# Where the context's keys and values of layer 1's second attention are made

## The chip, the cores and the metric

The kernel runs on one core of one Trainium2 chip. The metric is the device time of one execution in microseconds (us). A core has a matrix engine (TensorE, in the rows PE for its products and PEld for its weight loads), VectorE (DVE), ScalarE (ACT), GpSimd (POOL) and SyncE (SP), which here only issues DMAs. The engines run their own instruction streams and wait for each other by semaphores. TensorE has two clock levels, 1.2 and 2.4 GHz; the profile gives the granted one as a share of full speed (0.50 or 1.00, or a mean of both).

## The reference

A batch of 2 sequences of 256 tokens with 128 channels (`x`) passes four layers. Each layer adds an attention sublayer and a feed-forward sublayer to `x`, gated by `tanh` of a scalar, each on the plain layernorm of `x`. A context of 2 x 512 rows with 64 channels (`ctx_512`) goes into the attention of each layer. The two sublayers that matter here:

- Layer 0's feed-forward is a gated linear unit in simulated 4-bit floats: `down(silu(gate(x)) * up(x))`, where the inputs and weights of all three products are first rounded, in blocks of 16 numbers with an 8-bit scale for each block. The hidden tensor has 512 tokens by 512 numbers.
- Layer 1's attention sublayer is two attentions in a row, each with 16 heads of 32 numbers, scores by `softmax`, an output product, a layernorm and a small GELU network. The first is of the tokens on themselves, and keeps only later keys. The second has queries from the tokens and keys and values from the layernorm of the context:

```
yn = _ln(ctx, lny_g, lny_b)
k = einsum('btc,hcd->bhtd', yn, wk)
v = einsum('btc,hcd->bhtd', yn, wv)
```

Neither `yn` nor `k` nor `v` depends on `x`.

## The kernel before

The 512 tokens lie as 4 tiles of 128 rows (`NT`), the 1024 context rows as 8 tiles. All weights are packed by sublayer; each sublayer's pack is loaded while the sublayer before it works, in two SBUF regions that take turns (`weights_even`, `weights_odd`). `begin(n)` is the SP code that waits for pack n and issues the load of pack n + 1, in the first layernorm block of each sublayer.

The order of work is written out by hand. The program is a list of blocks (`together`): within a block each engine has its own stream, and a block ends when every engine has finished its stream. Three helpers make nearly all blocks:

- `products(items, ...)`: a list of matrix products. Item n goes to PSUM bank n mod 8, and is copied out by ScalarE or VectorE as the item says. TensorE waits for a bank from the ninth item on. `vector_first` is work that VectorE does ahead of its copies, `meanwhile` work for POOL.
- `layernorm(...)`: VectorE measures and normalises, ScalarE takes one square root (L317) in between and, where asked, copies the turned result out; TensorE turns it with `transpose`, behind some filler products (`keep_busy`).
- `row_attention(...)`: one whole attention. TensorE makes the scores by query, VectorE takes their maxima (L978), TensorE turns these (L856, the shift), makes the scores by key and adds the shift, ScalarE takes exponentials (L959), POOL adds them up (L943) and, where only later keys count, masks them (L931), and TensorE weighs the values. `vector_first` and `scalar_first` are run ahead of all that on their engines.

In layer 0's feed-forward (`layer0_ffn`), after the quantised input is turned, a block of eight items makes the gate and up products: ScalarE applies Silu to four, VectorE multiplies by the other four. A block of its own then quantises the hidden tensor on VectorE alone, 21 passes that each wait for the one before; TensorE has twelve filler products in that block, released by the third-last pass:

```
pe.wait_ge(dve_step.sem, dve_step.at(dve_step.now - 2))
keep_busy(12)
```

Then TensorE turns the quantised tensor (L1362) and makes the down product.

In layer 1's attention (`layer1_attention`) SP loads the context rows with the first layernorm. They are normalised on VectorE at the head of the first attention (`normalise_context` as `vector_first`, with a square root on ScalarE). Ahead of the second attention a `products` block of two items turns them and applies gain and bias (L1427, L1431), while POOL clears the half of `ctxnT` that has no channels. `rows32` then makes the operands of the second attention in one block of twenty items: 4 of queries, 8 of keys, 8 of values, copied out by ScalarE and VectorE in turn (L1020).

Of the kernel before, what the change touches and what calls it, by code (L numbers as in the profile page):

```python
# [22 lines left out]
P = 128  # L23
B = 2
# [66 lines left out]
def flamingo(nc, dram, stop_after=None):  # L91
    with ExitStack() as ctx:
# [156 lines left out]
        def products(items, meanwhile=None, vector_first=None):  # L249
# [11 lines left out]
            with together() as block:  # L261
# [13 lines left out]
                @block.scalar  # L275
                def _(act):
                    for n, (who, _, take) in enumerate(items):
                        if who == "act":
                            act.wait_ge(mm_ready.sem, mm_ready.at(n + 1))
                            take(act, ps[:, n % NBANK, :]).then_inc(*act_freed.up())  # L280
# [465 lines left out]
        def row_attention(D, Lk, qT, kT, value, y, fold, later_only=False, vector_first=None, scalar_first=None):  # L746
# [54 lines left out]
            with together() as block:  # L801
                @block.tensor
                def _(pe):
# [6 lines left out]
                    def scores_by_query(s):  # L810
# [5 lines left out]
                        if rounds == 2:  # L816
                            q0 = b * S + r * P
                            return [(ps[:, s % 3, 0:Lk], qT[rows, g, q0:q0 + P], kT[rows, g, b * Lk:(b + 1) * Lk])]
                        return [(ps[:, s % 3, half(t)], qT[rows, g, b * S + t * P:b * S + (t + 1) * P],
                                 kT[rows, g, b * Lk:(b + 1) * Lk]) for t in range(2)]  # L820

                    def scores_by_key(u):
# [11 lines left out]
                        return [(bank[:, half(k)], kT[rows, g, b * Lk + (2 * r + k) * P:b * Lk + (2 * r + k + 1) * P],  # L834
# [169 lines left out]
        masked = arena[:, 4096:6144].rearrange("p (u a q) -> p u a q", u=8, a=2)  # L1004

        def rows32(Wq, Wk, Wv, srcT, kvT, Lk):

            qT = arena[:, 0:2048].rearrange("p (g t) -> p g t", g=4)
            at = 2048 if Lk == S else 4096
            kT = arena[:, at:at + 4 * B * Lk].rearrange("p (g t) -> p g t", g=4)  # L1010

            def project(bank, W, g, src):

                for j in range(4):
                    last = nc.tensor.matmul(bank[32 * j:32 * j + 32, :], W[:, 4 * g + j:512:NH], src, start=True,
                                            stop=True, tile_position=(0, 32 * j))
                return last
# [287 lines left out]
        def layer0_ffn():  # L1305
            w = weights("L0f")
            layernorm(xn, x, sync=begin(1))
# [676 lines left out]
```

## Time and profile before

| | |
|---|---|
| median of 3 runs | 1045.7 us (1034.93 to 1048.22) |
| the profiled execution's own time | 1049.21 us |
| its span, first to last instruction | 1047.4 us |
| TensorE products | 885.1 us busy, 85% of the span |
| VectorE | 519.4 us, 50% |
| ScalarE | 433.4 us, 41% |
| POOL | 221.9 us, 21% |
| mean granted TensorE clock | 0.926 |

The busy shares are means over a chain of blocks with different limits; a product's end is modelled, so a busy TensorE is not one at its peak. In a row of the time line, the bracket at the end tells how long the engine was idle before it and what released it; PEq is the barrier between two blocks.

### The profile page before, as it was taken

Reading aid. Unit: us, or ns where it says so; the run is one execution under the profiler, and the core shown is the slowest. Engines: PE = TensorE matmul, PEld = TensorE weight load, DVE = VectorE, ACT = ScalarE, POOL = GpSimd, SP = SyncE. Lnnn points to the kernel's source line nnn. Section 1 sums busy time; section 2 is a strip of 40 time slices with the busy share of each in tenths; the row PEclk is TensorE's granted clock in tenths of the full one; section 3 lists DMA queues with packets and bytes.
Section 4 is the critical chain, followed back from the end, with each engine's and each line's share of the span. In section 5 each row is a group of like instructions: output and inputs, shape, how many; then the busy total and the mean of one; then the engine's idle time right before and its main releaser. Section 6 shows DMA issues by size and latency. Waiting matters only on the chain. (4 is left out here: it accounts for less than half of the span.)

```text
span 1047.4 us, 16751 instructions
## 1 busy us (share of the span) xinstructions
PE 885.1 (85%) x6397; PEld 523.4 (50%) x6403; DVE 519.4 (50%) x1259; ACT 433.4 (41%) x658; POOL 221.9 (21%) x291
## 2 busy tenths in 40 slices
PE   5898985357897689986989889999789798799798
PEld 3562443134655346654437356666645476244476
DVE  4686855745522466724522655553256313586322
ACT  3362762022433225543541434443248332177432
POOL 5200000002660018870000035555200400000000
PEclk9998995687878899999899999999899899899899
DMA  5820003050000000000400400000050030420000
GB/s 157 207 57 1 1 1 142 0 211 1 1 1 1 1 0 2 2 1 15 109 1 1 194 1 2 2 1 1 13 146 10 15 79 1 130 97 1 1 1 11
DMA packets 10350, 42.36 MB, mean 40 GB/s; under 512 B 2040, under 2 KB 6008, under 8 KB 8904
## 3 DMA queue, kind: packets, MB, share of 16 engines
q1 hardware_dynamic: 9968, 40.12, 12.3%
q10 hardware_dynamic: 304, 1.18, 0.4%
q8 instruction: 51, 0.84, 0.3%
q14 instruction: 27, 0.22, 0.1%
HBM read 37.10 MB, written 4.19 MB: 39 GB/s over the span
## 5 line engine op out<-in xcount | busy, mean ns | idle before, releaser
L292 PE MATMUL ps<-arena 96*128 96x256 bf16 (+4 forms) x1472 | 254.9, 408 | 7.8 <-PEq L105 3.2
L292 PEld LDWEIGHTS ps<-arena 32*128 32x128 f32 (+2 forms) x1472 | 162.3, 166 | 54.8 <-DVE negmax L705 19.1
L978 DVE TENSOR_REDUCE negmax<-ps 128x1 f32<-128x512 f32 (+1 forms) x160 | 106.3, 687 | 99.5 <-PE ps L292 98.6
L705 DVE TENSOR_REDUCE negmax<-ps 128x1 f32<-128x512 f32 (+1 forms) x192 | 125.8, 686 | 39.4 <-PE ps L292 37.0
L292 PE MATMUL ps<-onesb 128*128 128x512 bf16 x243 | 85.5, 471 | 68.2 <-PEq L105 45.5
L959 ACT ACTIVATE probs<-ps 128x512 f32<-128x512 f32 x140 | 79.9, 597 | 126.9 <-PE ps L292 126.7
L688 ACT ACTIVATE probs<-ps 128x1024 f32<-128x1024 f32 x96 | 97.6, 1019 | 37.7 <-PE ps L292 37.1
L292 PEld LDWEIGHTS ps<-onesb 128*128 128x128 bf16 x243 | 24.1, 111 | 109.8 <-issue 71.6
L292 PE MATMUL ps<-xnT,weights_odd 128*128 128x512 f32 x160 | 73.7, 593 | 2.2 <-PEq L105 1.4
L931 POOL TENSOR_TENSOR arena<-probs,consts 128x256 f32<-128x256 f32 x32 | 20.4, 636 | 230.1 <-ACT probs L959 230.1
L1717 ACT ACTIVATE probs<-ps,weights_odd 128x512 f32<-128x512 f32 x64 | 44.0, 687 | 58.7 <-PE ps L292 58.6
L646 PE MATMUL ps<-probs,big_v 128*32 128x256 f32 x768 | 61.4, 391 | 2.5 <-ACT probs L688 2.0
L292 PEld LDWEIGHTS ps<-weights_odd,probs 128*128 128x128 f32 x512 | 59.2, 192 | 6.0 <-issue 5.7
L1761 DVE SCALAR_TENSOR_TENSOR yT<-ps,prob,yT 128x128 f32<-128x128 f32 x64 | 22.5, 351 | 76.4 <-PE ps L292 76.4
L292 PE MATMUL ps<-shiftT,onesb 32*128 32x512 bf16 (+1 forms) x160 | 59.5, 397 | 0.3 <-ACT probs L959 0.3
L292 PE MATMUL ps<-weights_odd,probs 128*128 128x128 f32 x512 | 59.6, 275 | 0.0
L681 ACT COPY arena<-ps 2x1024 bf16<-2x1024 bf16 x32 | 32.0, 1000 | 58.6 <-PE ps L618 57.8
L943 POOL TENSOR_TENSOR x<-probs 128x256 f32<-128x256 f32 x32 | 23.4, 732 | 148.1 <-ACT probs L959 148.1
L317 ACT ACT_TABLE_LOAD x12 | 15.4, 1283 | 73.9 <-PEq L105 73.9
L943 POOL TENSOR_TENSOR arena<-probs 128x256 f32<-128x256 f32 x52 | 37.2, 724 | 40.4 <-ACT probs L959 40.4
L292 PEld LDWEIGHTS ps<-xnT,weights_odd 128*128 128x128 f32 x160 | 29.5, 191 | 24.3 <-issue 23.9
L292 PE MATMUL ps<-weights_even,yT 128*128 128x128 f32 x208 | 26.7, 289 | 7.1 <-PEq L105 7.1
(266 smaller groups left out, 1279.0 us busy)
## 6 DMA issues: line engine op xcount, KB each, us to landing
weights_odd<-in_w_L1f SPq DMA_DIRECT2D x1, 5120.0 KB, 14.7
weights_odd<-in_w_L2f SPq DMA_DIRECT2D x1, 4954.0 KB, 15.9
weights_odd<-in_w_L3f SPq DMA_DIRECT2D x1, 4180.0 KB, 15.3
weights_even<-in_w_L1x SPq DMA_DIRECT2D x1, 3594.0 KB, 11.7
arena<-q_scratch SPq DMA_DIRECT2D x24, 96.0 KB
arena<-context_q_scratch SPq DMA_DIRECT2D x24, 96.0 KB
context_k_scratch<-yT SPq DMA_DIRECT2D x4, 384.0 KB, 3.6
weights_even<-in_w_L2x SPq DMA_DIRECT2D x1, 1056.0 KB, 8.0
```

The lines of the kernel that those rows point to most:

```text
L292: return nc.tensor.matmul(out, lhsT, rhs, start=start, stop=stop, skip_group_check=skip)
L317: nc.scalar.activation(rstd[:, 0:tiles], rstd[:, 0:tiles], ACT.Sqrt).then_inc(*act_step.up())
L646: last = nc.tensor.matmul(ps[at:at + SLOT, 6, 0:S], st.value(b, kt, h0 + j), probs3[:, u % 3, half(j)], start=kt == 0, stop=kt == nkt - 1, ...
L681: nc.scalar.copy(st.q[0:2, h0:h0 + R, b * S:(b + 1) * S], turned.rearrange("p (j q) -> p j q", q=S)).then_inc(*shift_ready.up())
L688: nc.scalar.activation(probs3[:, n % 3, :], ps[:, i:i + 2, :].rearrange("p a q -> p (a q)"), ACT.Exp, scale=scale).then_inc(*probs_ready.up())
L705: nc.vector.tensor_reduce(negmax[:, chunk % 2, t, j:j + per_bank], ps[:, n % 2, :].rearrange("p (a k) -> p a k", k=Lk), AX, MAX, negate=Tr ...
L931: nc.gpsimd.tensor_tensor(masked[:, u % ring, :, :], diagonal, keep, MUL) \
L943: nc.gpsimd.tensor_tensor(total_, first, second, ADD).then_inc(*folded.up())
L959: nc.scalar.activation(prob(u), ps[:, 3 + u % 3, :], ACT.Exp, scale=scale) \
L978: nc.vector.tensor_reduce(into, scores, AX, MAX, negate=True).then_inc(*reduced.up())
L1717: nc.scalar.activation(hT[:, e % 2, f, :], ps[:, f, :], ACT.Relu, bias=w("b1")[:, n:n + 1]) \
L1761: nc.vector.scalar_tensor_tensor(acc[:, t, :], ps[:, 4 + t, 0:P], prob8[:, t, e:e + 1], acc[:, t, :], MUL, ADD).then_inc(*dve_freed.up())
```

## The change

The keys and values of the context, with the layernorm and the turning that they need, move from layer 1 into layer 0's feed-forward.

- SP issues the load of the context rows behind the load of layer 1's weights, in the first layernorm of the feed-forward.
- VectorE normalises the context at the head of the gate and up block. ScalarE takes that square root ahead of its Silus (`scalar_first`, new in `products`); POOL clears the unused half of `ctxnT` there.
- The block that quantises the hidden tensor is now a `products` block: quantisation on VectorE as `vector_first`, and beside it 18 items on TensorE and ScalarE (`context_operands32`): 2 that turn the context, 8 of keys, 8 of values, all copied out by ScalarE. The twelve filler products are gone. TensorE first waits for layer 1's weights, and its first key product waits until ScalarE has copied both turned halves.
- The block that turned the context ahead of the second attention goes, `normalise_context` goes from the first attention, and `rows32` makes only the 4 query items for the second one.
- Since keys and values now have to last through the first attention, they get other places in SBUF, and `kT` becomes a list of slices: keys in four pieces of the arena, values in the upper half of `big_v` and of `yT`. The context rows lie in `x2` and `x3` while layer 0 runs, and the masked probabilities and four of the second attention's ring buffers have new places.

```diff
-        def products(items, meanwhile=None, vector_first=None):
+        def products(items, meanwhile=None, vector_first=None, scalar_first=None):
...
                 def _(act):
+                    if scalar_first:
+                        scalar_first(act)
...
                 n = u % ring
-                return probs[:, n * BANK:(n + 1) * BANK] if n < 8 else arena[:, n * BANK + 6144:n * BANK + 6656]
+                return probs[:, n * BANK:(n + 1) * BANK] if n < 8 else arena[:, n * BANK + 2048:n * BANK + 2560]
...
-        masked = arena[:, 4096:6144].rearrange("p (u a q) -> p u a q", u=8, a=2)
+        masked = arena[:, 6144:8192].rearrange("p (u a q) -> p u a q", u=8, a=2)
+
+        ctx_rows = x2[:, :, :].rearrange("p t c -> p (t c)").rearrange("p (t c) -> p t c", t=8)
+        ctx_normed = x3[:, :, :].rearrange("p t c -> p (t c)").rearrange("p (t c) -> p t c", t=8)
+        ctxnT = y[:, 0:2, :].rearrange("p a t -> p (a t)")
+
+        def project(bank, W, g, src):
+
+            for j in range(4):
+                last = nc.tensor.matmul(bank[32 * j:32 * j + 32, :], W[:, 4 * g + j:512:NH], src, start=True,
+                                        stop=True, tile_position=(0, 32 * j))
+            return last
+
+        context_keys = [arena[:, 4096:5120], arena[:, 5120:6144], arena[:, 10240:11264], arena[:, 11264:12288]]
+        context_values = [big_v[:, 2048:4096], yT[:, 4:8, :].rearrange("p g t -> p (g t)")]
+
+        def context_operands32(w):
+
+            def turned(bank, h):
+                if h == 0:
+                    nc.tensor.wait_ge(loaded[0].sem, loaded[0].at(0))
+                for t in range(4):
+                    last = nc.tensor.transpose(bank[0:64, tokens(t)], ctx_normed[:, 4 * h + t, :], ident)
+                return last
+
+            def turned_taken(bank, h):
+                return nc.scalar.activation(ctxnT[0:64, h * BANK:(h + 1) * BANK], bank[0:64, :], ACT.Identity,
+                                            bias=w("a2_lny_b", 64), scale=w("a2_lny_g", 64))
+            items = [("act", lambda bank, h=h: turned(bank, h), lambda act, bank, h=h: turned_taken(bank, h))
+                     for h in range(2)]
+
+            def keys(bank, g, a):
+                if g == a == 0:
+                    nc.tensor.wait_ge(act_freed.sem, act_freed.at(2))
+                return project(bank, w("a2_wk"), g, ctxnT[:, a * BANK:(a + 1) * BANK])
+            for g in range(4):
+                for a in range(2):
+                    items.append(("act", lambda bank, g=g, a=a: keys(bank, g, a),
+                                  lambda act, bank, g=g, a=a: nc.scalar.copy(context_keys[g][:, a * BANK:(a + 1) * BANK], bank)))
+            for t in range(8):
+                items.append(("act", lambda bank, t=t: mm(bank, ctxnT[:, tokens(t)], w("a2_wv")),
+                              lambda act, bank, t=t: nc.scalar.copy(context_values[t // 4][:, t % 4 * 512:(t % 4 + 1) * 512], bank)))
+            return items
...
+            kT = [arena[:, 2048 + 512 * g:2560 + 512 * g] for g in range(4)] if Lk == S else context_keys
...
+            def add(product, dst):
+                who = "dve" if len(items) % 2 else "act"
+                items.append((who, product, taken(dst, who)))
             for g in range(4):
-                def product(bank, g=g):
-                    return project(bank, Wq, g, srcT)
-                who = "dve" if len(items) % 2 else "act"
-                items.append((who, product, taken(qT[:, g, :], who)))
-            for g in range(4):
-                for a in range(B * Lk // BANK):
-                    def product(bank, g=g, a=a):
-                        return project(bank, Wk, g, kvT[:, a * BANK:(a + 1) * BANK])
-                    who = "dve" if len(items) % 2 else "act"
-                    items.append((who, product, taken(kT[:, g, a * BANK:(a + 1) * BANK], who)))
-            for t in range(B * Lk // P):
-                def product(bank, t=t):
-                    return mm(bank, kvT[:, tokens(t)], Wv)
-                who = "dve" if len(items) % 2 else "act"
-                items.append((who, product, taken(big_v[:, t * 512:(t + 1) * 512], who)))
+                add(lambda bank, g=g: project(bank, Wq, g, srcT), qT[:, g, :])
+            if Lk == S:
+                for g in range(4):
+                    add(lambda bank, g=g: project(bank, Wk, g, kvT), kT[g])
+                for t in range(4):
+                    add(lambda bank, t=t: mm(bank, kvT[:, tokens(t)], Wv), big_v[:, t * 512:(t + 1) * 512])
             products(items)
...
             def value(b, kt, h):
-                at = (b * (Lk // P) + kt) * 512 + h * SLOT
-                return big_v[:, at:at + SLOT]
+                if Lk == S:
+                    at = (b * 2 + kt) * 512 + h * SLOT
+                    return big_v[:, at:at + SLOT]
+                at = kt * 512 + h * SLOT
...
-            layernorm(xn, x, sync=begin(1))
+            def start(sp):
+                begin(1)(sp)
+                sp.dma_start(ctx_rows[:, :, :], dram["ctx"]).then_inc(*ctx_loaded.up(16))
+            layernorm(xn, x, sync=start)
+
+            def normalise_context(dve):
+                dve.wait_ge(ctx_loaded.sem, ctx_loaded.at(0))
+                statistics(dve, ctx_rows, 8, 64)
+                normalise(dve, ctx_normed, ctx_rows, 8, 64)
...
-            products(items)
+            products(items, vector_first=normalise_context, scalar_first=root_of_variance,
+                     meanwhile=lambda pool: nc.gpsimd.memset(ctxnT[64:P, :], 0.0))
             hq = arena[:, 6144:8192]
-            with together() as block:
-                @block.vector
-                def _(dve):
-                    quantise(dve, hq, [hid], w("s_in_down"), sg)
-
-                @block.tensor
-                def _(pe):
-                    pe.wait_ge(dve_step.sem, dve_step.at(dve_step.now - 2))
-                    keep_busy(12)
+            products(context_operands32(weights("L1x")),
+                     vector_first=lambda dve: quantise(dve, hq, [hid], w("s_in_down"), sg))
...
-                if causal:
-                    row_attention(32, Lk, qT, kT, value, [y], fold, later_only=True, vector_first=normalise_context,
-                                  scalar_first=root_of_variance)
-                else:
-                    row_attention(32, Lk, qT, kT, value, [y], fold)
+                row_attention(32, Lk, qT, kT, value, [y], fold, later_only=causal)
...
-            def start(sp):
-                begin(2)(sp)
-                sp.dma_start(ctx_rows[:, :, :], dram["ctx"]).then_inc(*ctx_loaded.up(16))
-
-            layernorm(xn, x, sync=start)
+            layernorm(xn, x, sync=begin(2))
             layernorm(x2, xn, affine=(w("ln1_g"), w("ln1_b")))
             layernorm(xn, x2, transposes=[(xnT[:, :], w("a1_lnx_g"), w("a1_lnx_b")),
                                           (ynT[:, :], w("a1_lny_g"), w("a1_lny_b"))])
-            mha("a1_", x2, "later", ynT[:, :], S)
+            mha("a1_", x2, True, ynT[:, :], S)
             layernorm(x2, x3, affine=(w("ln2_g"), w("ln2_b")),
                       first=lambda: nc.vector.tensor_tensor(x3[:, :, :], x3[:, :, :], x2[:, :, :], ADD))
 
-            items = []
-            for h in range(2):
-                def product(bank, h=h):
-                    for t in range(4):
-                        last = nc.tensor.transpose(bank[0:64, tokens(t)], ctx_normed[:, 4 * h + t, :], ident)
-                    return last
-
-                def take(act, bank, h=h):
-                    return nc.scalar.activation(ctxnT[0:64, h * BANK:(h + 1) * BANK], bank[0:64, :], ACT.Identity,
-                                                bias=w("a2_lny_b", 64), scale=w("a2_lny_g", 64))
-                items.append(("act", product, take))
-            products(items, meanwhile=lambda pool: nc.gpsimd.memset(ctxnT[64:P, :], 0.0))
             layernorm(xn, x2, transposes=[(xnT[:, :], w("a2_lnx_g"), w("a2_lnx_b"))])
-            mha("a2_", x2, None, ctxnT, CTX)
+            mha("a2_", x2, False, None, CTX)
```

## Rows read from the trace of the kernel before

**Rows 1.** time line ahead of layer 1's second attention: start us, us, engine, line.
```profile
347.98 0.69 DVE L345 TENSOR_TENSOR x<-x,weights_even 128x512 f32<-128x512 f32 x1
...
350.07 1.63 ACT L1431 ACTIVATE y<-ps,weights_even 64x512 f32<-64x512 f32 x2 [4.21 <-PE ps L1427]
...
352.00 0.87 DVE L306 BATCH_NORM_STATS2 stats<-x 128x6 f32<-128x128 f32 x4 [3.33 <-PEq L105]
...
361.69 0.69 DVE L1020 COPY arena<-ps 128x512 f32<-128x512 f32 x1 [1.02 <-PE ps L1015]
...
375.60 0.69 DVE L1020 COPY big_v<-ps 128x512 f32<-128x512 f32 x1 [1.02 <-PE ps L292]
376.58 0.34 PEld L292 LDWEIGHTS ps<-arena 32*128 32x128 f32 x6 [1.85 <-issue]
...
377.75 3.79 DVE L978 TENSOR_REDUCE negmax<-ps 128x1 f32<-128x512 f32 x6 [1.45 <-PE ps L292]
```

**Rows 2.** time line, start of layer 1's first attention.
```profile
241.41 1.11 DVE L306 BATCH_NORM_STATS2 stats<-tmp 128x6 f32<-128x64 f32 x8 [0.32 <-PEq L105]
...
245.71 2.60 DVE L978 TENSOR_REDUCE negmax<-ps 128x2 f32<-128x512 f32 x4
...
248.81 0.40 PE L856 MATMUL ps<-constb,row_parts 128*128 128x128 bf16 x2 [0.41 <-DVE row_parts L986]
...
254.83 1.57 ACT L959 ACTIVATE probs<-ps 128x512 f32<-128x512 f32 x3 [3.92 <-PE ps L292]
```

**Rows 3.** time line of layer 0's feed-forward.
```profile
161.86 0.36 SPq L237 DMA_DIRECT2D weights_even<-in_w_L1x  x1
...
175.97 1.28 ACT L1336 ACT_TABLE_LOAD   x1 [7.24 <-PEq L105]
...
184.91 0.69 DVE L1344 TENSOR_TENSOR arena<-arena,ps 128x512 f32<-128x512 f32 x1 [1.03 <-PE ps L292]
...
202.22 5.03 PE L292 MATMUL ps<-onesb 128*128 128x512 bf16 x12 [17.36 <-DVE arena L1255]
...
203.46 2.29 DVE L1259 TENSOR_TENSOR arena<-arena,weights_odd 128x2048 f32<-128x2048 f32 x1
...
207.55 1.94 PE L1362 MATMUL ps<-consts,arena 128*128 128x128 f32 x16 [0.30 <-PEq L105]
...
210.58 3.81 PE L292 MATMUL ps<-big_v,arena 128*128 128x128 f32 x32 [1.09 <-PEq L105]
```

**Rows 4.** time line, start of layer 1's second attention.
```profile
384.44 0.28 PE L856 MATMUL ps<-constb,row_parts 128*128 128x128 bf16 x2 [0.98 <-DVE row_parts L986]
...
388.11 1.57 ACT L959 ACTIVATE probs<-ps 128x512 f32<-128x512 f32 x3 [1.67 <-PE ps L292]
```

**Rows 5.** one source line, L1253: count, ns min/median/max, first and last start.
```profile
L1253 DVE SCALAR_TENSOR_TENSOR weights_odd<-weights_odd x3: 683/683/685, 63.0 to 89.3; 128x512 f32<-128x512 f32 x3
L1253 DVE SCALAR_TENSOR_TENSOR arena<-arena x2: 693/1493/2293, 170.7 to 197.5; 128x512 f32<-128x512 f32 x1, 128x2048 f32<-128x2048 f32 x1
```

**Rows 6.** time line, sixteen turnings after the first and the second attention.
```profile
319.88 3.41 PE L1056 MATMUL ps<-consts,y 128*128 128x128 f32 x16 [1.03 <-PEq L105]
...
471.03 1.94 PE L1056 MATMUL ps<-consts,y 128*128 128x128 f32 x16 [1.02 <-PEq L105]
```

**Rows 7.** DMA issues: KB each, us to landing.
```profile
weights_even<-in_w_L1x SPq DMA_DIRECT2D x1, 3594.0 KB, 11.7
...
tmp<-in_ctx SPq DMA_DIRECT2D x1, 256.0 KB, 14.9
```

**Rows 8.** windows: stretch, us, each engine's busy (instructions), granted clock, DMA, GB/s.
```profile
264.00:272.00 8.00, 7.97 (x68) 5.21 (x70) 3.78 (x8) 3.10 (x6) 5.19 (x8) 0.52 0.01 2
...
280.00:288.00 8.00, 6.43 (x85) 4.67 (x89) 4.93 (x10) 4.13 (x9) 6.70 (x11) 1.00 0.01 2
...
304.00:312.00 8.00, 8.00 (x34) 3.91 (x27) 0.00 (x0) 1.78 (x3) 3.41 (x6) 0.50 0.01 2
...
376.00:392.00 16.00, 13.24 (x77) 6.33 (x79) 12.10 (x22) 4.34 (x8) 3.06 (x5) 1.00 0.00 0
```

More of the change, by code:

```diff
@@ L817, in scores_by_query @@
                             q0 = b * S + r * P
-                            return [(ps[:, s % 3, 0:Lk], qT[rows, g, q0:q0 + P], kT[rows, g, b * Lk:(b + 1) * Lk])]
+                            return [(ps[:, s % 3, 0:Lk], qT[rows, g, q0:q0 + P], kT[g][rows, b * Lk:(b + 1) * Lk])]
                         return [(ps[:, s % 3, half(t)], qT[rows, g, b * S + t * P:b * S + (t + 1) * P],
-                                 kT[rows, g, b * Lk:(b + 1) * Lk]) for t in range(2)]
+                                 kT[g][rows, b * Lk:(b + 1) * Lk]) for t in range(2)]
                     def scores_by_key(u):
@@ L833, in scores_by_key @@
                            shiftT[tile_, chunk % 2, :].unsqueeze(1).broadcast_to([RT, 2, S]), True, False)
-                        return [(bank[:, half(k)], kT[rows, g, b * Lk + (2 * r + k) * P:b * Lk + (2 * r + k + 1) * P],
+                        return [(bank[:, half(k)], kT[g][rows, b * Lk + (2 * r + k) * P:b * Lk + (2 * r + k + 1) * P],
                                  qT[rows, g, b * S:(b + 1) * S]) for k in range(2)]
@@ L1006, in rows32 @@
         def rows32(Wq, Wk, Wv, srcT, kvT, Lk):
             qT = arena[:, 0:2048].rearrange("p (g t) -> p g t", g=4)
[L1009 to L1016, printed above, removed]
-                return last
+            kT = [arena[:, 2048 + 512 * g:2560 + 512 * g] for g in range(4)] if Lk == S else context_keys
@@ L1022, in rows32 @@
             items = []
+            def add(product, dst):
+                who = "dve" if len(items) % 2 else "act"
+                items.append((who, product, taken(dst, who)))
             for g in range(4):
[L1024 to L1038 removed]
+                add(lambda bank, g=g: project(bank, Wq, g, srcT), qT[:, g, :])
[4 more added lines that the diff above has]
+                    add(lambda bank, t=t: mm(bank, kvT[:, tokens(t)], Wv), big_v[:, t * 512:(t + 1) * 512])
             products(items)
             def value(b, kt, h):
[L1042 to L1043 removed]
+                if Lk == S:
+                    at = (b * 2 + kt) * 512 + h * SLOT
+                    return big_v[:, at:at + SLOT]
+                at = kt * 512 + h * SLOT
+                return context_values[b][:, at:at + SLOT]
             def fold(n, j):
@@ L1418, in layer1_attention @@
                                           (ynT[:, :], w("a1_lny_g"), w("a1_lny_b"))])
-            mha("a1_", x2, "later", ynT[:, :], S)
+            mha("a1_", x2, True, ynT[:, :], S)
             layernorm(x2, x3, affine=(w("ln2_g"), w("ln2_b")),
                       first=lambda: nc.vector.tensor_tensor(x3[:, :, :], x3[:, :, :], x2[:, :, :], ADD))
-            items = []
-            for h in range(2):
-                def product(bank, h=h):
-                    for t in range(4):
-                        last = nc.tensor.transpose(bank[0:64, tokens(t)], ctx_normed[:, 4 * h + t, :], ident)
-                    return last
-                def take(act, bank, h=h):
-                    return nc.scalar.activation(ctxnT[0:64, h * BANK:(h + 1) * BANK], bank[0:64, :], ACT.Identity,
-                                                bias=w("a2_lny_b", 64), scale=w("a2_lny_g", 64))
-                items.append(("act", product, take))
-            products(items, meanwhile=lambda pool: nc.gpsimd.memset(ctxnT[64:P, :], 0.0))
             layernorm(xn, x2, transposes=[(xnT[:, :], w("a2_lnx_g"), w("a2_lnx_b"))])
-            mha("a2_", x2, None, ctxnT, CTX)
+            mha("a2_", x2, False, None, CTX)
             with together() as block:
@@ L1441, in _ @@
                     nc.vector.scalar_tensor_tensor(x[:, :, :], x3[:, :, :], gate(1, 0), x[:, :, :], MUL, ADD)
-        ctx_rows = tmp[:, :, :].rearrange("p t c -> p (t c)").rearrange("p (t c) -> p t c", t=8)
-        ctx_normed = ynT[:, :].rearrange("p (t c) -> p t c", t=8)
-        ctxnT = y[:, 0:2, :].rearrange("p a t -> p (a t)")
         def layer1_ffn():
@@ L1592, in layer2_attention @@
             qT = arena[:, 0:4096].rearrange("p (g t) -> p g t", g=8)
-            kT = arena[:, 4096:12288].rearrange("p (g t) -> p g t", g=8)
+            kT = [arena[:, 4096 + 1024 * g:5120 + 1024 * g] for g in range(8)]
             halves_of_v = [big_v, yT[:, :, :].rearrange("p g t -> p (g t)")]
@@ L1611, in product @@
                         return mm(bank, w("Wk")[rows, g * P:(g + 1) * P], ctxT[rows, b * BANK:(b + 1) * BANK])
-                    items.append((whose(items), product, taken(kT[:, g, b * BANK:(b + 1) * BANK], whose(items))))
+                    items.append((whose(items), product, taken(kT[g][:, b * BANK:(b + 1) * BANK], whose(items))))
             for t in range(B * CTX // P):
```

4 lines of the change are left out of this document (removed).

## The prediction

> **What bounds the kernel now.** The program is a long chain of blocks, each closed by a barrier, so an engine's share over the whole span says little: what counts is which wait ends a block. I read the time line first, at the three places that the edit touches, and then the granted clock by stretch.
>
> Ahead of the second attention [rows 1], VectorE ends one layernorm at 348.67 (347.98 + 0.69) and starts the next at 352.00. Between them stands only the small block that turns the normalised context (ScalarE's two copies out take 1.63). Then the projections: the copy at 361.69 is the fourth, the last of the queries; the one at 375.60 is the last of the values; the attention starts at 376.58. Each of these copies waits for TensorE (the rows' last bracket, 1.02 <-PE ps), so TensorE sets the block's length.
>
> At the start of the first attention [rows 2], VectorE normalises the context rows from 241.41 and takes its first scores only at 245.71. TensorE then turns the shift at 248.81, and the first exponential is at 254.83.
>
> In layer 0's feed-forward [rows 3], VectorE quantises until 205.75 (203.46 + 2.29) while TensorE has only twelve filler products, which end at 207.25 (202.22 + 5.03): the fillers, not the quantisation, end the block, and the turning of its result starts at 207.55.
>
> **Part A, the turning block goes from the layer-1 path.** 352.00 - 348.67 = 3.33, less one block gap of 0.29 (376.58 - 375.60 - 0.69): 3.0 gained.
>
> **Part B, sixteen products and their copies go from there.** After the edit the queries' last copy has the place of the values' last copy: 375.60 - 361.69 = 13.9 gained. That is sixteen items at 0.87.
>
> **Part C, the context's layernorm goes from the first attention's start.** In the second attention the first reduction starts 377.75 - 376.58 = 1.17 after the first weight load, with nothing ahead of it on VectorE. At the first attention that would be 241.41 + 1.14 = 242.55 instead of 245.71: 3.2 gained. What is late next there is TensorE's first products, which start with the block.
>
> **Part C2, the clock at that start.** From turning the shift to the first exponential the first attention took 254.83 - 248.81 = 6.02, the second 388.11 - 384.44 = 3.67 [rows 2, 4], and the same two turnings took 0.40 and 0.28: the first ran at the 1.2 GHz level, behind the stall that part C removes, the second at 2.4. Bounds: 0, if the clock falls there anyway, and 6.02 - 3.67 = 2.35; a loss is excluded, since the stretch is already at the low level. I take 2.35, as the second attention's start is then the nearest row.
>
> **Part D, what is put into the feed-forward.** (1) The fillers go: the next block starts 0.29 after 205.75 instead of at 207.55, 1.5 gained. (2) The cover: the moved work, by its cost where it was, is 3.0 + 13.9 = 16.9 on TensorE and ScalarE, beside a quantisation that starts 0.3 after 185.60 (184.91 + 0.69) and ends at 205.75, so 19.8 long. It ends 2.9 early and costs nothing. ScalarE now takes every item; even at 1.63 / 2 = 0.82 each it keeps up with 0.87. VectorE's passes are not slower beside other engines: the same 512-column pass took 683 ns during an attention and 693 alone [rows 5]. If TensorE stayed at the low level throughout, sixteen items would take 13.9 more and the block would end 11.0 late. (3) TensorE now stands still for the last 2.9 before the result is turned. Sixteen such turnings took 1.94 at the high level and 3.41 where the clock was low [rows 6]: 1.5 lost. Bounds: 0, if the clock holds over a pause of this length, and 1.5 + 3.8 if the down product (3.81 [rows 3]) runs at half speed too. I take 1.5, because the fillers stood in just this place and nothing of their kind is left. D sums to 0.
>
> The Trainium skill ("TensorE: Matmul & The Clock Gate", Part 1, What's actually happening) says that the throttled state is the default and that activity releases it; by that rule the fillers were doing work, and (3) is paid, while rows alone would allow 0 and a sum 1.5 larger.
>
> **Part E, the context's layernorm beside the gate and up products.** It takes 4.3 [rows 2] from 175.97 [rows 3], to 180.3. Four multiplies of 0.69 then end at 183.1, but the last one waits for TensorE until 184.91: no cost. ScalarE takes the square root first and then loads the Silu table (1.28, [rows 3]) behind it, at worst at 181.6; all eight products have their own PSUM bank, so TensorE waits for neither. The context's rows follow layer 1's weights on SP's queue: those were issued at 161.86 and landed 11.7 later, at 173.6 [rows 3, 7]; 256 KB behind 3594 KB is an estimated 0.8 more, 174.4, ahead of 175.97, and a further 1.8 of lateness (184.91 - 183.1) would still be covered. Nothing on SP or POOL stands behind the moved issue and the moved memset. TensorE's new wait for the weights (173.6) is over before 185.9. The moves in SBUF change no instruction's shape: 0.
>
> **Sum.** 3.0 + 13.9 + 3.2 + 2.35 + 0 + 0 = 22.4. The profiled execution took 1049.2 (span 1047.4), 3.5 above the median of 1045.7: 1026.8 for its like, **1023.3** for the median. About 2% (20.9, so below 1024.8) is what a measurement of this kernel tells from no change; the forecast lies just beyond it.
>
> **Rivals.**
> (1) The clock gives nothing back: C2 is 0. 20.1 gained, 1025.6, within 2%; with the upper bound of D3 1029.4. For it: the first attention also drops to 0.52 in 264:272 and 0.50 in 304:312, with TensorE 7.97 and 8.00 busy there [rows 8], where no stall precedes. The Trainium skill ("TensorE: Matmul & The Clock Gate", A second HAM failure mode: psum-queue depth-cycling) tells of a clock that swings on short idle bits between groups of products; these rows agree with it. Against it: the second attention, same code, holds 1.00 from its start.
> (2) The first attention stays at the high level throughout. POOL's count paces it: 11 instructions in 8 us at clock 1.00, 8 at 0.52, 6 at 0.50 [rows 8]. The first costs 8 x 3/11 = 2.2, the second 8 x 5/11 = 3.6, twice if its next 8 us are alike: 9.5 more, 1013.8. For it: the spread of the shown runs, 1034.93 to 1048.22, is of this size. Against it: the edit touches nothing in those two stretches.
> (3) Slower: the second attention loses its clock. Today twenty items (17.4 at 0.87) run into it; then only the queries' four items do. Its 94.5 (376.58 to 471.03 [rows 1, 6]) at the low level would take 11/8 as long, 35.4 more: 1058.7. It outweighs the gain from 22.4 / 0.375 = 60 us at the low level on. Against it: the first attention's low stretches come to far less than that, and 376:392 is at 1.00 with stretches of TensorE idle in it.
> (4) The change doesn't hide what it moves: the products outlast the quantisation by D2's 11.0, 1034.3. For it: TensorE pauses between turning the context and the first key product, as ScalarE must copy both halves first. Against it: it needs the low level through all sixteen items on end, 27.8 of dense products, and the same sixteen took 13.9 in layer 1 after a like pause.
>
> **Numbers.** Forecast 0.42, (1) 0.30, (2) 0.22, (3) 0.02, (4) 0.04. The range goes from (2) less the few us by which the shown runs of one kernel differ, 1011, to (1) with D3's upper bound and the same margin, 1031. Faster by over 2%: two thirds of the forecast, a third of (1), all of (2): 0.60. Slower: (3), 0.02. Within: 0.38.
>
> **What would show it.** After: attention's first reduction about 1.2 behind its block's start; four projections before the second attention and a block gap of 0.3; the quantisation still 19.8 long, with the last ScalarE copy before its end, and the turning 0.3 behind it. Wrong would be: copies that end behind VectorE's last pass, a first multiply in the gate block that waits for the context rows, or a granted clock under 1 in the second attention.

## The result and the profile after

In the first comparison the changed kernel ran at a median of 1015.0 us (1014.41 to 1018.35, 4 runs) against 1046.5, a ratio of 0.972 (95% interval 0.966 to 0.979). Two later comparisons of the same pair gave 0.977 (0.971 to 0.984) and 0.975 (0.970 to 0.980). Against the 2% that tells a change from none here, the first interval lies wholly beyond it; the other two reach just across.

The executions of either kernel lie in groups by time. Of 59 times on record of the kernel before, 14 are 1034.9 to 1037.5 (the lower group, median 1035.5) and 45 are 1045.3 to 1051.9 (the upper group, median 1048.1), none between. Of 14 of the changed kernel, 6 took 1014.4 to 1015.4, one 1018.4, one 1020.6, and 6 took 1022.2 to 1026.5; their median is 1019.5. The first four happened to lie in the lower part.

| | before | after |
|---|---|---|
| profiled execution | 1049.2 | 1014.65 |
| span | 1047.4 | 1012.6 |
| TensorE products busy | 885.1 | 864.2 |
| mean granted clock | 0.926 | 0.954 |

The two profiled executions differ by 34.8 in span. By stretches, from the time lines of both:

| stretch | before | after | gained |
|---|---|---|---|
| up to the load of layer 1's weights | 161.86 | 161.57 | 0.3 |
| layer 0's feed-forward, to the load of layer 1's second pack | 53.20 | 54.60 | -1.4 |
| to TensorE's first product of the first attention | 26.35 | 25.70 | 0.65 |
| to VectorE's first reduction | 4.30 | 1.13 | 3.2 |
| to the turning of the shift | 3.10 | 3.11 | 0 |
| to the first exponential | 6.02 | 4.86 | 1.2 |
| to the end of the first attention | 64.72 | 56.30 | 8.4 |
| to the end of the layernorm ahead of the gap (348.67, now 335.07) | 29.12 | 27.80 | 1.3 |
| gap where the turning block stood | 3.33 | 0.63 | 2.7 |
| to the second attention's first reduction | 25.75 | 11.50 | 14.25 |
| second attention | 92.96 | 92.95 | 0 |
| from there to the store of the result | 574.3 | 570.1 | 4.2 |

The time line of the changed feed-forward answers to [rows 3]:

```profile
175.72 1.11 DVE L308 BATCH_NORM_STATS2 stats<-x 128x6 f32<-128x64 f32 x8 [0.32 <-PEq L105]
...
179.27 0.60 ACT L1378 ACTIVATE arena<-ps 128x512 f32<-128x512 f32 x1
...
184.65 0.69 DVE L1386 TENSOR_TENSOR arena<-arena,ps 128x512 f32<-128x512 f32 x1 [1.03 <-PE ps L294]
...
185.67 2.29 DVE L1240 TENSOR_REDUCE weights_odd<-arena 128x128 f32<-128x2048 f32 x1 [0.33 <-PEq L105]
186.30 1.44 ACT L1032 ACTIVATE y<-ps,weights_even 64x512 f32<-64x512 f32 x2 [1.91 <-PE ps L1028]
...
187.79 7.10 PE L1015 MATMUL ps<-y,weights_even 128*32 128x512 f32 x64 [1.09 <-ACT y L1032]
...
201.99 0.58 ACT L1047 COPY yT<-ps 128x512 f32<-128x512 f32 x1 [0.27 <-PE ps L294]
203.21 2.29 DVE L1293 TENSOR_TENSOR arena<-arena,weights_odd 128x2048 f32<-128x2048 f32 x1
...
206.05 3.11 PE L1398 MATMUL ps<-consts,arena 128*128 128x128 f32 x16 [4.09 <-PEq L105]
...
210.09 5.42 PE L294 MATMUL ps<-big_v,arena 128*128 128x128 f32 x32 [0.93 <-PEq L105]
...
216.17 0.33 SPq L237 DMA_DIRECT2D weights_odd<-in_w_L1f  x1
```

VectorE starts on the context's rows at 175.72 with no wait for them. The first Silu comes at 179.27, behind the square root and the table load, and the last multiply still waits for TensorE, so the block is as long as before (9.97 from its start to the quantisation, 9.95 before). In the quantisation the last of ScalarE's copies ends at 202.57 (201.99 + 0.58), VectorE at 205.50. TensorE has been idle 4.09 when it starts to turn, and the turning takes 3.11 where [rows 3] had 1.94, the down product 5.42 where they had 3.81.

TensorE and ScalarE at the start of the first attention, and VectorE's rows from there to the second, answer to [rows 2] and [rows 1]:

```profile
241.87 1.15 PE L294 MATMUL ps<-arena 32*128 32x256 f32 x12 [1.05 <-PEq L105]
...
246.11 0.29 PE L858 MATMUL ps<-constb,row_parts 128*128 128x128 bf16 x2 [0.64 <-DVE row_parts L988]
...
250.97 1.08 ACT L961 ACTIVATE probs<-ps 128x512 f32<-128x512 f32 x2 [2.86 <-PE ps L294]
```

```profile
243.00 2.60 DVE L980 TENSOR_REDUCE negmax<-ps 128x2 f32<-128x512 f32 x4 [1.45 <-PE ps L294]
...
306.85 0.42 DVE L1003 TENSOR_TENSOR y<-ps,rden 128x256 f32<-128x256 f32 x1
...
334.38 0.69 DVE L347 TENSOR_TENSOR x<-x,weights_even 128x512 f32<-128x512 f32 x1
335.70 0.87 DVE L308 BATCH_NORM_STATS2 stats<-x 128x6 f32<-128x128 f32 x4 [0.62 <-PEq L105]
...
345.06 0.69 DVE L1056 COPY arena<-ps 128x512 f32<-128x512 f32 x1 [1.02 <-PE ps L1015]
347.20 3.79 DVE L980 TENSOR_REDUCE negmax<-ps 128x1 f32<-128x512 f32 x6 [1.45 <-PE ps L294]
```

The first reduction starts 1.13 behind TensorE, not 4.30. The end of one layernorm (334.38 + 0.69) and the start of the next (335.70) are now 0.63 apart. The copy at 345.06 is the fourth and last, and the attention's first reduction follows at 347.20.

What the sum did not have is in the windows over the end of the first attention (stretch, us, busy us and instructions of PE, PEld, DVE, ACT and POOL, granted clock, DMA). Before, beside [rows 8]:

```profile
292.00:302.00 10.00, 8.32 (x95) 5.37 (x92) 5.25 (x11) 5.49 (x11) 7.78 (x12) 1.00 0.01 2
302.00:312.00 10.00, 9.66 (x52) 5.29 (x52) 0.63 (x2) 2.41 (x5) 5.23 (x8) 0.52 0.01 2
312.00:322.00 10.00, 7.84 (x53) 5.44 (x53) 1.26 (x4) 1.92 (x4) 1.32 (x2) 0.50 0.00 0
```

And after:

```profile
292.00:302.00 10.00, 8.97 (x81) 5.39 (x76) 2.04 (x5) 4.84 (x9) 7.34 (x13) 1.00 0.00 0
302.00:312.00 10.00, 6.30 (x70) 4.87 (x70) 1.49 (x5) 3.23 (x6) 2.02 (x4) 1.00 0.01 2
312.00:322.00 10.00, 7.04 (x39) 4.25 (x38) 4.83 (x22) 3.97 (x5) 0.00 (x0) 1.00 0.00 0
```

TensorE stands at 0.50 from 302 on in the one and at 1.00 throughout in the other. The 8.4 and the 1.3 lie there and, less, in the attention's start. The edit changes nothing in that stretch but the place of the masked probabilities in SBUF.

### The profile page after: what moved, and what is told of

Same layout as the page of the kernel before. It is cut to its first block and busy times, and to the rows that moved or that the text cites. A ratio compares the mean times of both kernels' runs of the same rounds, so it can differ in the third digit from the quotient of the medians.

```text
span 1012.6 us, 16722 instructions
## 1 busy us (share of the span) xinstructions
PE 864.2 (85%) x6391; PEld 512.3 (51%) x6391; DVE 514.0 (51%) x1251; ACT 437.7 (43%) x666; POOL 221.8 (22%) x291
## 5 line engine op out<-in xcount | busy, mean ns | idle before, releaser
L294 PE MATMUL ps<-arena 96*128 96x256 bf16 (+4 forms) x1472 | 248.7, 401 | 5.8 <-PEq L105 3.2
L294 PEld LDWEIGHTS ps<-arena 32*128 32x128 f32 (+2 forms) x1472 | 159.1, 163 | 51.5 <-DVE negmax L707 18.5
L294 PE MATMUL ps<-onesb 128*128 128x512 bf16 x231 | 78.7, 456 | 56.6 <-PEq L105 51.2
L294 PEld LDWEIGHTS ps<-xnT,weights_odd 128*128 128x128 f32 x160 | 29.5, 191 | 24.3 <-issue 23.9
```

The costliest lines, as they stand in the source:

```text
L294: return nc.tensor.matmul(out, lhsT, rhs, start=start, stop=stop, skip_group_check=skip)
```

## The experiments

Two theories were set up for the first attention's clock. STALL: VectorE's context layernorm at its head set off all its low stretches, so that taking it away brought the clock back. PLACE: the low stretches come and go by themselves.

**The layernorm alone moved.** To the kernel before:

```diff
-            products(items)
+            products(items, vector_first=normalise_context, scalar_first=root_of_variance)
...
-                    row_attention(32, Lk, qT, kT, value, [y], fold, later_only=True, vector_first=normalise_context,
-                                  scalar_first=root_of_variance)
+                    row_attention(32, Lk, qT, kT, value, [y], fold, later_only=True)
```

> The kernel before, with the context's layernorm alone moved beside the gate and up products; turning, keys, values and fillers stay where they were. Two theories of the first attention's low clock. STALL: VectorE's stall at its start (245.71 - 241.41 = 4.3) sets off the low stretches of the whole attention; then this kernel gains 3.2 for the stall, about 1.2 up to the first exponential and 8.4 + 1.3 behind it (the differences between the two traces), together 14, some 1032. PLACE: the low stretches fall where they fall and the stall has no part; then it gains 3.2 and some tenths, some 1043, and the first attention keeps stretches near 0.50.

Measured: 1032.5 (1031.5 to 1033.4), ratio 0.987 (0.980 to 0.993). The time is STALL's. The trace is not: the windows over the attention's start show a low stretch of some 17 us, from 249 on, with no stall ahead of it.

```profile
242.00:248.00 6.00, 5.08 (x30) 3.08 (x31) 3.63 (x8) 1.13 (x2) 0.00 (x0) 1.00 0.00 0
248.00:256.00 8.00, 7.48 (x50) 5.39 (x48) 4.41 (x8) 3.34 (x7) 3.95 (x7) 0.57 0.01 2
256.00:264.00 8.00, 7.26 (x67) 5.15 (x69) 2.41 (x5) 2.32 (x5) 5.11 (x8) 0.50 0.00 0
```

The end of this attention was at 1.00. The four runs lie 3.0 under the lower group of the kernel before, about the size of part C (3.2); against the upper group they looked like 15.6. A total was read here as the proof of a mechanism that its own trace denies.

**The stall put back into the changed kernel**, as a layernorm of the same shape whose result is not used:

```diff
+            def stall(dve):
+                statistics(dve, ctx_normed, 8, 64)
+                normalise(dve, spare, ctx_normed, 8, 64)
...
+                    row_attention(32, Lk, qT, kT, value, [y], fold, later_only=True, vector_first=stall,
+                                  scalar_first=root_of_variance)
```

> The changed kernel with a layernorm of the same shape (8 tiles of 64, result not used) put back on VectorE at the head of the first attention. STALL: the 3.2 and the clock's 11 are lost again, 1028 or more, with granted clock near 0.5 in long parts of the first attention. PLACE: 3.2 to 4.4 lost, 1018 to 1020, and the first attention stays at 1.00 behind its first 12 us.

Measured: 1025.5 (1020.9 to 1033.1), ratio 0.981 (0.973 to 0.989), between the two theories, and too wide to tell. By stretches its profiled execution (1028.3) lost 3.3 up to the first reduction and 1.1 to 1.2 from the shift to the first exponential, 1.9 in the rest of this attention, and the other 7 in stretches that the edit leaves alone.

**The stall put back, with TensorE kept busy in it:**

```diff
+                            if later_only and n == 2:
+                                keep_busy(17, 6)
+                            elif n < behind and n % 3 == 2:
                                 keep_busy(3, 6)
```

> As x2_stall_back, with VectorE's stall of 4.3 put back, but with seventeen instead of three filler products on TensorE behind the first three scores (3.6 of work at the high level, which lies inside the stall). STALL in its weaker form (TensorE's pause in the stall lowers the clock behind it): the first exponential comes 3.6 to 4.5 behind turning the shift, as in the changed kernel, and the time is 1015 + 3.2, about 1018, with little scatter. PLACE: as x2, 1020 to 1033, with a low stretch from about 248 on.

Measured: 1020.4 (three runs at 1019.8 to 1020.6, one at 1030.6), ratio 0.979 (0.971 to 0.987).

```profile
248.00:256.00 8.00, 6.46 (x47) 3.99 (x45) 5.87 (x12) 3.23 (x5) 1.03 (x2) 1.00 0.00 0
256.00:264.00 8.00, 7.11 (x62) 5.29 (x62) 2.80 (x5) 1.82 (x4) 5.45 (x9) 0.57 0.01 2
264.00:272.00 8.00, 6.49 (x87) 4.21 (x88) 5.31 (x12) 4.42 (x10) 6.28 (x10) 1.00 0.00 0
```

From copying the shift to the first exponential it took 2.99, at 1.00; the stalled kernels took 5.53 to 5.64 there, the others 3.60 to 4.53. So TensorE's pause in the stall does lower the clock right behind it, and fillers hold it; but a low stretch comes at 256 all the same. STALL holds for the start alone.

**Once more the kernel before, and once more the changed one:**

> The kernel before, unchanged, for one more look. Its 16 other executions lie in two groups, 5 at 1034.9 to 1037.5 and 11 at 1045.3 to 1050.3. TAIL: the groups differ in whether the end of the first attention (302 to 322 in the profile) is at clock 0.50; in the upper group it is there again, in the lower it is missing, and the stretch from the first exponential to the attention's end is then about 59 instead of 64.7. PLACE: the low stretches lie elsewhere in each execution, and this one shows another pattern.

> The changed kernel, unchanged. PLACE: as its four runs so far, 1014.4 to 1018.4, but the profile shows low stretches of other lengths at the start of the first attention than 248 to 260. If the changed kernel has an upper group too, one of these runs lies near 1025.

The kernel before took 1048.2, and the end of its first attention was at 0.50 again, from 301.5 to about 329. No execution of its lower group was profiled. The nearest is one of the kernel before without its twelve fillers (below), of 1037.5, whose first attention is at 1.00 from 276 to its end. From the first exponential to the end of the first attention, the first profile of the kernel before and this one:

```profile
254.83:319.55 64.72, 56.09 (x552) 36.50 (x546) 26.78 (x56) 24.56 (x47) 41.52 (x64) 0.76 0.00 1
```

```profile
254.58:313.99 59.41, 51.06 (x552) 34.07 (x546) 27.02 (x56) 24.64 (x47) 41.57 (x64) 0.86 0.00 1
```

That is 5.3 of the 12.6 between the medians of the two groups. The changed kernel took 1014.4, 1023.7, 1024.8 and 1026.1; its profiled execution, 1024.8, in the same windows as above:

```profile
292.00:302.00 10.00, 9.35 (x63) 5.09 (x59) 2.04 (x5) 3.73 (x7) 5.70 (x10) 0.67 0.00 0
302.00:312.00 10.00, 8.87 (x55) 4.90 (x55) 0.63 (x2) 2.37 (x4) 3.57 (x6) 0.50 0.00 1
312.00:322.00 10.00, 8.05 (x36) 7.30 (x37) 1.22 (x4) 2.34 (x4) 0.00 (x0) 0.50 0.01 2
```

Up to the first attention's last exponentials the two executions of one program agree within 0.1 in each stretch. Then this one drops at 295, takes 62.84 instead of 56.30 to the attention's end and 43.55 instead of 39.93 from there to the second attention's first reduction, 10.2 in all; the times differ by 10.2. From there on they agree again. So the changed kernel has an upper group too, and in this execution the drop at the end of this attention makes all of its distance. The instructions ahead of the drop are the same in both, and so is what TensorE did: in the two windows of 2 us from 292 to 296 it was busy 1.35 and 2.00 in either.

**Fillers at the end of the kernel before's first attention:**

```diff
+                            elif later_only and total < n < total + behind:
+                                keep_busy(3, 0)
```

> The kernel before with fifteen filler products more in the first attention, three behind each of the five steps after its last scores by query. TAIL (the end of the first attention loses its clock because too little runs on TensorE there, and this makes the upper group): all runs lie in the lower group, 1035 to 1039, median 1037, though work was only added. If the upper group has another cause: two groups again, median about 1047 or some us more for the fillers.

Measured: 1049.8 (1042.2 to 1050.8), ratio 1.004 (0.999 to 1.008): the upper group stayed. For the first drop they come too late: the clock fell at 301.7, as the first of them began; it was back at 308.5 and not at 323 or 329. But this execution (1047.4) lost more elsewhere. From the second attention's first reduction to the load of layer 2's second pack it took 205.38, where the kernel with the layernorm alone moved, shown second, took 198.36:

```profile
374.95:580.33 205.38, 183.12 (x1438) 112.12 (x1442) 92.14 (x214) 84.36 (x146) 68.14 (x97) 0.95 0.07 17
```

```profile
365.75:564.11 198.36, 176.94 (x1443) 107.07 (x1442) 92.15 (x214) 84.08 (x146) 68.14 (x97) 0.99 0.07 17
```

So the upper group is not the end of the first attention alone.

**More of them, and from one step earlier on, in the changed kernel:**

```diff
+                            elif later_only and n in (total, total + 1):
+                                pe.wait_ge(reduced.sem, reduced.at(n - 2))
+                                keep_busy(5, n % 3)
+                            elif later_only and total + 1 < n < total + behind:
+                                keep_busy(3, 0)
```

> The changed kernel with fillers at the end of the first attention from the step behind the last scores by query on: five, five, and three at each of the next four steps (22, about 4.7 of work at the high level, of which TensorE's waits there hide some 3). HOLD: they keep the clock; no execution lies in the changed kernel's upper group (1023.7 to 1026.1), all at 1015 to 1020. NOT HELD: two groups again, the upper one shorter, since in x6 the fillers cut the low stretch from 20 to 7; 1016 and 1022.

Measured: 1020.3, four runs within 1019.8 to 1020.8.

```profile
292.00:302.00 10.00, 10.00 (x77) 5.13 (x72) 2.04 (x5) 3.73 (x7) 5.41 (x9) 1.00 0.00 0
302.00:312.00 10.00, 8.00 (x75) 4.93 (x75) 1.26 (x4) 2.73 (x6) 3.96 (x6) 1.00 0.01 2
312.00:322.00 10.00, 7.07 (x51) 5.12 (x50) 5.05 (x22) 3.19 (x6) 0.00 (x0) 1.00 0.00 0
```

No run lies in the upper group, and in the profiled execution the end of the attention is at 1.00. The fillers cost there: 58.06 from the first exponential to the end, where the unfilled kernel took 55.68 and 56.30 or, dropped, 62.84. In these four runs they buy an even time, not a better one: the changed kernel's median over all its runs is 1019.5.

**The same fillers in the kernel before:**

> The kernel before with x7's 22 fillers at the end of the first attention, so that both kernels can be set against each other without that low stretch. If the change is worth what the forecast's sum says and the rest of the measured gain is how often the end of the first attention loses its clock, these runs lie 20.7 to 22.9 above x7's 1020.3, at 1041 to 1043, in one group, and faster than most runs of the kernel before (1045 to 1052), though work was only added. If the two groups have another cause too, runs at 1048 and more remain.

Measured: 1044.6, 5 runs at 1038.9 to 1041.0 and 7 at 1044.6 to 1046.1, ratio 0.998 (0.994 to 1.001). The range shrank from 17 to 7, but two groups remain, so the end of the first attention, at 1.00 in the profiled execution (1041.0), is not all of it. What makes the last 4.6 was not shown, as no execution of the upper seven was profiled. Executions also differ further on: from the second attention's first reduction to the load of layer 2's second pack, and from there to the load of layer 3's first, the first profile of the changed kernel took 198.4 and 172.5, that of the kernel before 200.0 and 174.8. The medians of the two filled kernels are 24.3 apart; the lower five of this one lie 20.6 above the other.

**Fillers kept in the quantisation's block of the changed kernel:**

```diff
+            def fill(pe):
+                pe.wait_ge(act_freed.sem, act_freed.at(16))
+                keep_busy(15)
```

> The changed kernel with fifteen filler products behind the last value product in the quantisation's block, to bridge TensorE's pause of 4.09. If the pause is what the turning and the down product pay for (10.12 from their start to the next layer against 7.51 before), this stretch comes back to about 7.5 and the kernel gains 2.6: 1012.4. If something else made them slow, the stretch stays at 10.1 and the time at 1015. If the fillers outlast VectorE the block ends later and part of the gain is lost.

```profile
204.28 3.40 PE L296 MATMUL ps<-onesb 128*128 128x512 bf16 x15
...
205.70 2.29 DVE L1295 TENSOR_TENSOR arena<-arena,weights_odd 128x2048 f32<-128x2048 f32 x1
...
208.53 1.94 PE L1403 MATMUL ps<-consts,arena 128*128 128x128 f32 x16 [0.85 <-PEq L105]
...
211.56 3.81 PE L296 MATMUL ps<-big_v,arena 128*128 128x128 f32 x32 [1.09 <-PEq L105]
...
216.03 0.33 SPq L237 DMA_DIRECT2D weights_odd<-in_w_L1f  x1
```

The stretch from the turning to the load of layer 1's second pack took 7.50 (216.03 - 208.53), as expected, against 10.12; the turning is back at 1.94, the down product at 3.81. The time, 1017.1 (1014.8 to 1023.0), can't show 2.6 among groups 10 apart.

**No fillers in the kernel before:**

> The kernel before without the twelve fillers and with nothing in their place. The next block starts 1.5 earlier; if the pause is what costs, the turning and the down product then take about 10.1 instead of 7.5, and the sum is 1.1 slower, 1047.6; if the clock held they would take 7.5 and the sum be 1.5 faster, 1045. Either is below what the total tells, so the stretch itself is read.

```profile
203.11 2.29 DVE L1259 TENSOR_TENSOR arena<-arena,weights_odd 128x2048 f32<-128x2048 f32 x1
...
205.95 3.65 PE L1357 MATMUL ps<-consts,arena 128*128 128x128 f32 x16 [21.43 <-PEq L105]
...
210.53 3.81 PE L292 MATMUL ps<-big_v,arena 128*128 128x128 f32 x32 [0.94 <-PEq L105]
...
215.00 0.36 SPq L237 DMA_DIRECT2D weights_odd<-in_w_L1f  x1
```

The stretch took 9.05 (215.00 - 205.95), 1.5 more than before, and began 1.25 earlier, counted from the start of the quantisation: about even. The time says the same, 1044.2, ratio 0.998 (0.993 to 1.003). Here the down product ran at its full rate behind a slow turning; in the changed kernel it did not.

**Both fillings, and the changed kernel a third time:**

> x7 with the fifteen fillers of x3 behind the last value product as well. They gave back the turning and the down product (7.50 from the turning to layer 1's load against 10.12): 2.6 less the 0.3 by which the turning began later, so 1013 to 1017 where x7 is at 1015 to 1020.

> The changed kernel, unchanged, for the two groups: 5 of its 8 executions lay at 1014.4 to 1018.4, 3 at 1023.7 to 1026.1; of the kernel before 8 of 29 in its lower group. If the change has no part in the odds, the upper group holds here too in most executions, with a median of 1024; if it has, most lie at 1014 to 1018. The mean gain of the like groups stays 20.7 to 23 in either case.

Both fillings gave 1017.4 (three runs at 1016.8 to 1017.8, one at 1026.5), ratio 0.974 (0.968 to 0.980), 3 less than the tail's alone; beside it the changed kernel gave 1021.4 (1014.7 to 1026.5), 0.975 (0.970 to 0.980). That it beats the changed kernel is not shown, and its run at 1026.5 shows that the fillers don't rule out an upper time.

The third profile of the changed kernel, 1023.2, is an upper time of another make than the second. From the first exponential to the end of the first attention, and from there to the second attention's first reduction:

```profile
251.72:307.40 55.68, 45.26 (x552) 30.50 (x547) 26.48 (x56) 24.54 (x47) 41.61 (x64) 0.96 0.00 1
307.40:351.54 44.14, 29.87 (x153) 19.30 (x154) 16.28 (x64) 12.29 (x18) 0.00 (x0) 0.81 0.00 1
```

Here the clock fell only at 303.6. The attention itself is shorter than in the first profile (55.68 against 56.30); 4.2 are lost behind it (44.14 against 39.93), and 3.9 more in the two stretches named above (199.98 against 198.36, 174.77 against 172.53). So several stretches can drop, each by itself, and a time tells the group but not which of them did.

Half of the changed kernel's 14 runs lie at 1018.4 or less, a quarter of the 59 before in their lower group; whether the change has a part in these odds stays open.

## Why the prediction was right, and which steps missed

The sum said 22.4. Group against group by time, the change is worth 20.8 in the lower ones (1035.5 against the six runs about 1014.7), 23.9 in the upper ones (1048.1 against the six about 1024.2, which are not all alike), and 28.2 between the medians of all runs, since these lie in different groups. The first median, 1015.0, is 8.3 under the forecast's 1023.3 and next to rival (2)'s 1013.8; its cause is rival (2)'s in kind, the end of the first attention at the high level. That these four lay there was luck: another set of four had its median at 1024.2.

- **A**, 3.0: 2.7. The new gap between the blocks is 0.63, twice the 0.29 put in.
- **B**, 13.9: 14.25, some tenths of it in the layernorm ahead.
- **C**, 3.2: 3.2 (its sum put in 1.14 where its own difference is 1.17, which changes nothing). TensorE's first products are what comes next, as the step said.
- **C2**, 2.35: 1.2. The mechanism was right for these 5 us, its size was not. With the stall's pause filled, the stretch from copying the shift on takes 2.99 at 1.00; but without the stall the low level comes at 248 too, where the nearest row, the second attention's start, has none.
- **D1**, 1.5: 1.25, the gap again being wider. **D2**, 2.9 to spare: 205.50 - 202.57 = 2.93; rival (4) falls.
- **D3**, -1.5: -2.6. This is the term that was mis-sized. Behind the slow turning of the nearest row (3.41) the trace has a product of the same size at its full rate (3.81, at 324.21); here the down product was slow in part as well, within the upper bound of 5.3. In the six profiled executions with this pause unfilled the stretch took 10.1 to 11.0, in the two with kept fillers 7.5. The Trainium skill's page "TensorE: Matmul & The Clock Gate" (Part 1, What's actually happening: activity releases the throttle) had this pause paid; the trace agrees, 3.11 and 5.42 against 1.94 and 3.81.
- **E**, 0: 0.0 between these two executions.

The steps for which the edit itself answers come to 2.7 + 14.25 + 3.2 + 1.2 - 1.4 = 20.0. The rest of the 34.8 lies where the granted clock of the two executions differs: 9.7 in the first attention and behind it, 4.2 in the layers after, some tenths elsewhere.

The step that failed is the one that takes the median for its like: the profiled execution of before was read as a typical one with a fixed pattern, and the low stretch at its end as a property of the program. It is one of the ways in which the same program runs. Rival (2)'s "against", that the edit touches nothing there, holds but for the place of the masked probabilities, and was no argument: the same program changes there from one execution to the next. The spread of the three shown runs, 13.3, said so, and should have put the forecast at two places, 1012.5 (1034.93 less 22.4) and 1023.3 to 1025.8 (1045.7 and 1048.22 less 22.4). What sets a stretch's level in one execution and not in the next stays open.

Rival (1) is half borne out: the clock gave back 1.2 of 2.35 at the start. The swing that it speaks of is there; idle bits between groups of products don't tell the executions apart, as TensorE was equally busy ahead of the drop and where none came. Rival (3) didn't come in this execution: the second attention took 92.95 against 92.96, at 1.00 throughout, with four items ahead of it. In others a part of that attention can drop: with both fillings the window from 420 to 430 is at 0.83, and the turning behind the attention comes 94.9 after its first reduction, where the kernel before had 93.3 (471.03 - 377.75).

## What to carry to other kernels

Work whose operands are ready early is worth its whole length when it moves beside a long single-engine stretch with room to spare; the cover here was foreseen to 0.1. But look at what the engine does between the end of the moved work and the end of its cover: a pause there can be paid in the blocks behind it, 2.6 here. And where executions of one kernel lie in groups, compare group with group, and read a second profile of the same program before a mechanism is found for the difference.

## What the runs showed of the hardware

- The granted clock can fall on the same instructions in one execution and hold in the next: 10.2 us between two executions of one program that agree within 0.1 in each stretch up to there. The Trainium skill's page "TensorE: Matmul & The Clock Gate" (Part 1, What's actually happening) says that the count of slow products at a kernel's start differs from run to run, at under 1% of a typical span. Here the like of it lies in mid-kernel, at 10.2 of 1024.8, 1.0%.
- What TensorE did ahead of that fall doesn't tell the two executions apart: busy 1.35 and then 2.00 in two windows of 2 us, in both. Nor is it one place: falls came at 295, at 303.6 and in the stretches behind the second attention's start.
- The pause that TensorE has while VectorE's layernorm of 4.3 runs at the attention's head (3.13 idle in the kernel before) is followed by the low level in all six profiled executions that leave it unfilled (0.50 to 0.52, 5.53 to 5.64 from copying the shift to the first exponential); with fillers in it the same stretch ran at 1.00 (2.99).
- Fillers can even out a time without shortening it: 22 of them at the first attention's end gave 1019.8 to 1020.8, where the changed kernel alone gave 1014.4 to 1026.5. With the other fillers added, one run of four lay at 1026.5 all the same.
